# A four-stage graph and memory network on one core: 22 gather slots, 16-bit adjacency, scores and y through ScalarE

## The chip, the cores and the metric

The kernel runs on one core of a Trainium2 chip. The metric is the device time of one execution in microseconds; a kernel's figure is the median of its runs. The engines are called TensorE (PE), VectorE (DVE), ScalarE (ACT), GpSimd (POOL) and SyncE (SP) here, with the profile's short names in brackets.

## What is computed

There are 1250 nodes with 512 features and 21,250 directed edges, self loops among them. Four layers follow each other, each on a layer norm of x and added to x:

```python
x = x + L0_gnn(norm(x))     # graph convolution, batch norm, gelu
x = x + L0_ffn(norm(x))     # product-key memory, below
x = x + L1_gnn(norm(x))     # agg = A^T (x / sqrt(deg_out)); agg / sqrt(deg_in) @ W + b
x = x + L1_ffn(norm(x))     # one of 8 expert matrices per node

# product-key memory: 8 heads, 256 keys in each of two halves
q = (x @ Wq + bq).reshape(-1, 8, 128)
s1, s2 = q[..., :64] @ keys[:, 0].T, q[..., 64:] @ keys[:, 1].T
s1t, i1 = top_k(s1, 8); s2t, i2 = top_k(s2, 8)
scores, best = top_k(s1t[..., :, None] + s2t[..., None, :], 8)   # of 64 sums
indices = (i1 * 256 + i2)[best]                                   # 64 rows a node
inner = einsum("bd,bhkd->bhk", x, w_down[indices])
out = einsum("bhk,bhkd->bd", relu(inner) * softmax(scores), w_up[indices])
```

All of it is float32. The tables `w_down` and `w_up` have 65,536 rows each.

## The kernel before, in words

The nodes are padded to 1280 and stand as ten tiles of 128 partitions. The program of each engine is written out by hand, and semaphores alone join them. An engine works its own list in order, so an instruction that waits holds everything behind it on that engine.

**First graph layer.** The 0/1 counts of the adjacency are built on the chip from the edge lists into `AT` (ten tiles of 128 x 1280 float32). TensorE multiplies by it (L1212), then by the layer's weights (L1257); ScalarE takes the four output blocks out of PSUM (L587), and the two accumulators `acc` alternate between blocks. VectorE makes the batch norm's statistics, ScalarE the gelu.

**Memory layer.** For each node tile a *search* finds 64 row numbers a node, and then 64 *gathers* fetch the rows. Each gather is one indirect DMA that GpSimd issues (L472): 128 rows of 4096 bytes, the down and the up row of a table entry side by side, into one of 16 slots in the tile `big`. Two slots make a *group*; a tile has 32 groups (`NG`), and the ring holds 8 groups (`RING`). In each group VectorE waits for the landing and multiplies the down halves with y, the normed tile (L1015, one instruction for product and sum, whose two inputs `big` and `y` both lie in SBUF); ScalarE makes a diagonal matrix of the result (L649); TensorE multiplies the diagonal with the up halves and adds up in PSUM (L1325) and then raises `grp_done`. GpSimd reuses a slot when `grp_done` has passed its group (L468). ScalarE has four diagonal buffers (`DB`), so its group n waits for TensorE's group n-4 (L645).

**What runs beside it.** While the groups of tile i run, the same lists carry the search of tile i+1 and, by its early steps, of tile i+2. A table of group numbers, relative to the start of the searched tile, says when each engine does a step: y's statistics at -14 and y itself at -11 on VectorE, its transposition on TensorE at -10, queries at -9, -7, -5, -3 (L1285), scores of the eight heads at -6 to 4 (L1295). ScalarE copies queries out of PSUM at -8, -6, -4, -2 (L620), one group after TensorE. VectorE takes the eight largest of each half and their places straight from PSUM at -4 to 6 (L906, L909), two groups after TensorE; then it merges the halves and writes the row numbers `idx` at group 13, or 24 for tile 1, whose search is 11 groups late (`LATE`). GpSimd waits for `idx` before a tile's first gather.

**Second graph layer, interleaved.** When a tile's sum is complete, VectorE adds it to x (L879), norms the row (L893) into `gt`, and TensorE multiplies it with the tile's row of `AT` in 12 *units* (L1303, 4 feature blocks x 3 column chunks), one every second group; VectorE adds each unit into `outT` three groups later (L900). The last tile's 12 units come after the last group. Behind them come the weights of the second graph layer (L1350) and the experts, which use `big` and `AT` anew.

## Time and profile before

| | us |
|---|---|
| median of 3 runs | 1493.34 (1491.04 to 1497.67) |
| the profiled execution | 1490.55 |
| its span, first to last instruction | 1488.7 |
| start of the first and of the last gather | 357.3, 1320.2 |
| GpSimd busy with the 640 gathers | 668.1 |
| TensorE, VectorE, ScalarE busy over the span | 1196.9, 983.6, 430.4 |

Busy time counts an engine's instructions, not its waits. "Idle before" is the time that the engine stood ahead of an instruction, and what ended it; "issue" stands for a cost of the engine's own sequencer, "remote" for a releaser that the profile has no name for. A DMA share is the mean busy share of the core's 16 DMA engines; it can pass 1 a little. PEclk is TensorE's granted clock, 1.00 for 2.4 GHz and 0.50 for 1.2 GHz.

### The profile page before, as it was taken

The numbers are of one execution on the slowest core, as the hardware profiler recorded it, in microseconds if no ns is written. First come the engines' busy times: TensorE is split into PE (matmuls) and PEld (weight loads), VectorE is DVE, ScalarE is ACT, GpSimd is POOL, SyncE is SP. The second block draws the span as 40 slices with busy tenths as digits, with TensorE's granted clock in tenths as the row PEclk, the third lists the DMA queues.
The fourth block names the chain that finished last, engine by engine and source line by source line (L and its number), as shares of the span: only waits on it lengthen the run. The fifth ranks groups of instructions, "written<-read, shape, count | busy, mean of one in ns | idle before, by whom it ended". The sixth has DMA issues, their size and how long they took to land.

```text
span 1488.7 us, 16404 instructions
## 1 busy us (share of the span) xinstructions
PE 1196.9 (80%) x3844; PEld 573.8 (39%) x3845; DVE 983.6 (66%) x2823; ACT 430.4 (29%) x1129; POOL 713.9 (48%) x706
## 2 busy tenths in 40 slices
PE   0887799964878798887888889878898897779197
PEld 0444455542424343342443434434334243334043
DVE  4787880126687968959679598595895976555311
ACT  2667700025222332322223223222232222210010
POOL 2000000003677766767767677576676777642212
PEclk9999999975999999999999999999999999989689
DMA  9300000003999999999989999899999999975343
GB/s 350 120 1 1 0 1 0 1 0 118 339 347 329 353 367 354 351 338 364 372 292 353 339 340 369 304 365 356 336 353 332 354 362 375 359 259 214 150 152 107
DMA packets 105765, 378.76 MB, mean 254 GB/s; under 512 B 11824, under 2 KB 11826, under 8 KB 104536
## 3 DMA queue, kind: packets, MB, share of 16 engines
q0 software_dynamic: 94720, 343.40, 62.6%
q1 hardware_dynamic: 10968, 34.48, 6.3%
q8 instruction: 30, 0.49, 0.1%
q14 instruction: 47, 0.39, 0.1%
HBM read 359.53 MB, written 19.41 MB: 255 GB/s over the span
## 4 chain that ended last, share of the span: by engine, by line
PE 37%; DVE 24%; issue 11%; POOL 9%; another core or an unknown queue 6%; DMA 4%; DVEq 4%; ACT 4%; ACTq 1%; POOLq 0%; SPq 0%
PE tr L1325 11%; DVE big L1015 10%; POOL big L472 9%; PE acc L1212 6%; PE acc L1192 5%; PE acc L1285 3%; DVE topi L909 3%; PE acc L1303 3%; PE tr L1374 3%; PE tr L1350 2%; PE acc L1257 2%; DVE top L906 2%; DVE outT L756 2%; DMA big<-in_wdu,idx 2%
## 5 line engine op out<-in xcount | busy, mean ns | idle before, releaser
L472 POOL DMA_INDIRECT big<-in_wdu,idx x640 | 668.1, 1044 | 643.0 <-DVE idx L954 347.4
L1325 PE MATMUL tr<-big,diag 128*128 128x512 f32 x1280 | 625.1, 619 | 120.5 <-ACT diag L649 73.0
L1015 DVE CUSTOM_DVE_ANT_0 big<-big,y,prob 128x512 f32<-128x512 f32 x640 | 449.9, 746 | 62.1 <-DMA big<-in_wdu,idx 49.1
L1325 PEld LDWEIGHTS tr<-big,diag 128*128 128x128 f32 x1280 | 234.8, 194 | 433.7 <-issue 307.2
L649 ACT ACTIVATE diag<-ident,inner 128x128 f32<-128x128 f32 x640 | 219.4, 394 | 496.8 <-DVE inner L1015 298.0
L1192 PE MATMUL acc<-outT,diag 128*128 x612 | 121.4, 350 | 39.5 <-DVE outT L756 18.2
L1303 PE MATMUL acc<-AT,gt 128*128 128x512 f32 (+1 forms) x240 | 110.7, 547 | 32.8 <-issue 13.9
L906 DVE MAX8 top<-acc 128x8 f32<-128x256 f32 x160 | 60.8, 421 | 109.1 <-PE acc L1295 59.9
L756 DVE TENSOR_SCALAR outT<-big 128x1280 f16 x204 | 97.9, 547 | 35.1 <-PE acc L1192 30.5
L900 DVE TENSOR_TENSOR outT<-outT,acc 128x512 f32<-128x512 f32 (+1 forms) x120 | 69.8, 584 | 60.3 <-remote 43.7
L1192 PEld LDWEIGHTS acc<-outT,diag 128*128 x612 | 59.7, 98 | 98.0 <-issue 73.1
L1285 PEld LDWEIGHTS acc<-yT,qk 128*128 128x128 f32 x640 | 85.1, 208 | 26.7 <-issue 25.6
L1285 PE MATMUL acc<-yT,qk 128*128 128x128 f32 x640 | 85.9, 292 | 4.5 <-issue 2.7
L1212 PE MATMUL acc<-AT,big 128*128 128x512 f32 (+1 forms) x240 | 84.6, 513 | 0.0
L1303 PEld LDWEIGHTS acc<-AT,gt 128*128 128x128 f32 x240 | 41.7, 194 | 97.4 <-issue 93.4
L620 ACT ACTIVATE qT<-acc,par 128x128 f32<-128x128 f32 x80 | 25.0, 364 | 176.5 <-remote 82.2
L541 ACT ACTIVATE gt<-big 128x128 f16 x204 | 64.7, 387 | 20.3 <-PE acc L1192 14.6
L909 DVE FIND_INDEX8 topi<-top,acc 128x8 uint32<-128x256 f32 x160 | 65.8, 423 | 0.3 <-issue 0.3
L1295 PE MATMUL acc<-qk,qT 64*128 64x256 f32 x320 | 57.5, 438 | 4.9 <-DVEq L911 4.9
L1212 PEld LDWEIGHTS acc<-AT,big 128*128 128x128 f32 x240 | 45.4, 190 | 37.9 <-issue 37.3
L1135 DVE TENSOR_SCALAR pick<-x 128x1 int32<-128x1 f32 x14 | 2.2, 154 | 78.4 <-PE tr L1374 78.4
L1015 DVE DVE_READ_ACCUMULATOR2_ANT inner<- 128x1 f32 x640 | 51.8, 81 | 0.0
(213 smaller groups left out, 737.8 us busy)
## 6 DMA issues: line engine op xcount, KB each, us to landing
sorted_rows<-big SPq DMA_DIRECT2D x8, 1280.0 KB, 17.5
big<-in_wdu,idx POOLq DMA_INDIRECT x640
big<-in_we SPq DMA_DIRECT2D x8, 1024.0 KB, 13.9
x<-sorted_rows SPq DMA_DIRECT2D x14, 512.5 KB, 3.5
x<-in_x SPq DMA_DIRECT2D x1, 2304.0 KB
qk<-in_wq SPq DMA_DIRECT2D x1, 2048.0 KB, 19.8
big<-in_w0t SPq DMA_DIRECT2D x1, 1024.0 KB, 27.8
qk<-in_keys SPq DMA_DIRECT2D x1, 1024.0 KB, 19.5
```

The source lines that it names most:

```text
L472: pool.indirect_dma_start(out=k.big[:, slot * 2 * D:(slot + 1) * 2 * D], out_offset=None, in_=k.wdu_d, in_offset=bass.IndirectOffsetOnAxis ...
L649: ins = act.activation(k.diag[:, c * P:(c + 1) * P], k.ident[:, :], ACT.Relu, scale=k.inner[:, j:j + 1])
L756: dve.tensor_scalar(k.ohs[:, bass.ds(half + c * NPAD, NPAD)], k.iota[:, t * P:t * P + NPAD], k.key[:, bass.ds(q * BPS + c, 1)], None, ALU. ...
L900: dve.tensor_tensor(piece, piece, k.G[bank][:, 0:n], ALU.add).then_inc(k.g_used, 1)
L906: dve.max(k.top[:, c * HK + h * 8:c * HK + h * 8 + 8], k.S[h % 2][c][:, 0:NK])
L909: dve.max_index(k.topi[:, c * HK + h * 8:c * HK + h * 8 + 8], k.top[:, c * HK + h * 8:c * HK + h * 8 + 8], k.S[h % 2][c][:, 0:NK])
L1015: ins = dve.tensor_tensor_reduce(out=k.big[:, slot:slot + D], in0=k.big[:, slot:slot + D], in1=k.y[:, (i % 3) * D:(i % 3 + 1) * D], scale= ...
L1192: ins = pe.matmul(acc[:, c0:c0 + n], k.ohb[:, bass.ds(quarter + b * P, P)], k.ohs[:, bass.ds(half + b * NPAD + c0, n)], start=begin and b ...
L1212: return pe.matmul(k.acc[s][:, c0:c0 + n], k.h0[:, t * D + f * P:t * D + (f + 1) * P], k.AT[:, t * NPAD + c0:t * NPAD + c0 + n], start=(t ...
L1285: ins = pe.matmul(k.Q[:, (h % 4) * P:(h % 4 + 1) * P], k.wq[:, f * H * P + h * P:f * H * P + (h + 1) * P], k.yT[:, f * P:(f + 1) * P], sta ...
L1303: pe.matmul(k.G[bank][:, 0:n], k.h1[:, f * P:(f + 1) * P], k.AT[:, j * NPAD + c0:j * NPAD + c0 + n], start=True, stop=True).then_inc(k.g_r ...
L1325: ins = pe.matmul(k.O[i % 2], k.diag[:, c:c + P], k.big[:, slot:slot + D], start=(g == 0 and s == 0), stop=(g == NG - 1 and s == GS - 1))
```

## The change

**Slots.** `RING` goes from 8 to 11 groups, 22 slots: 16 in `big` as before and six in the upper half of `AT`. To free that half, the counts in `AT` (without the self loops, which VectorE now takes off ahead of the gathers) are copied by ScalarE to 16-bit integers in the lower half (`few`), before the output projection's blocks are taken out of PSUM; GpSimd waits for this (`few_ready`) before its ninth group. The descriptor scratch of the indirect DMAs is halved to 8192 bytes a partition.

**Units.** ScalarE widens a chunk of the counts to float32 again (`widen`) three groups ahead of the units that use it (one group ahead for the last). Tiles 0 to 7 are taken in pairs, two matmuls summed in PSUM per unit, so VectorE adds 72 units instead of 120, three to six groups later; the first 12 are copies.

**y.** VectorE only makes the factor and the shift (`y_inv`); ScalarE writes y to SBUF for the transposition and, at group 2 of the tile before, to a PSUM bank of its own, from which VectorE's row products read it. The same split holds for the row norm ahead of the units (`x_inv`, `x_norm`).

**Scores.** TensorE writes both halves of a head to one pair of banks; ScalarE copies them to SBUF (`copy_scores`), and VectorE searches there, with its maxima in one group and their places in the next.

**Order.** The table becomes three: `FIRST` for tiles 0 and 1, `SECOND` for tile 2, `STEADY` for the others. In `STEADY` queries come at -28, -20, -12, -4, scores every fourth group from -24, ScalarE's copies four groups behind each, VectorE's maxima seven groups behind the scores, and `idx` at group 19 (20 in `SECOND`; 25 in `FIRST`, which copies one group behind).

```diff
-RING = 8
+RING = 11
-UNITS = [(f, c0, n) for f in range(FT) for c0, n in CHUNKS]
+UNITS = [(f, c0, n) for c0, n in CHUNKS for f in range(FT)]
-Y_STATS, Y_NORM = -14, -11
-HEADS = (-4, -3, -1, 0, 2, 3, 5, 6)
-BEST, PLACE, CODES, MATCH, ROWS, INDEX, SOFTMAX = 8, 9, 10, 11, 12, 13, 15
-Y_ROOT, Y_FLIP, Y_COPY = -13, -10, -9
-QUERIES = (-9, -7, -5, -3)
-Q_COPY = (-8, -6, -4, -2)
-SCORES = (-6, -5, -3, -2, 0, 1, 3, 4)
+class Places:
+    def __init__(self, y_stats, y_inv, y_norm, y_copy, y_keep, queries, q_lag, scores, s_lag, m_lag, sums):
...
+        self.queries, self.q_copy = queries, [q + q_lag for q in queries]
+        self.s_copy = [s + s_lag for s in scores]
+        self.maxes = [s + s_lag + m_lag for s in scores]
+        self.finds = [s + s_lag + m_lag + 1 for s in scores]
+        self.match, self.rows, self.index, self.exps, self.softmax = sums + 4, sums + 5, sums + 6, sums + 5, sums + 11
+STEADY = Places(-36, -32, -32, -28, 2, [8 * c - 28 for c in range(4)], 4, [4 * h - 24 for h in range(H)], 4, 3, 13)
+FIRST = Places(-6, -4, -3, -1, 1, [0, 2, 6, 8], 1, [2 * h + 2 for h in range(H)], 1, 1, 19)
+SECOND = Places(-28, -23, -21, -18, 2, [-18, -13, -9, -4], 4, [3 * h - 14 for h in range(H)], 3, 2, 14)
+UNIT_TILES = [(0, 1), (2, 3), (4, 5), (6, 7), (8,), (9,)]
...
+    k.S = k.acc[1][:, 0:1024].rearrange("p (c n) -> p c n", c=2)
+    k.slot = [k.big[:, s * 1024:(s + 1) * 1024] for s in range(16)]
+    k.slot += [k.AT[:, NT * NPAD // 2 + s * 1024:NT * NPAD // 2 + (s + 1) * 1024] for s in range(RING * GS - 16)]
+    k.few = k.AT[:, 0:NT * NPAD // 2].bitcast(I16)
+    k.Y = [banks[2], banks[5]]
...
 (GpSimd)
-            r = g % RING
-            pool.wait_ge(k.grp_done, i * NG + g + 1)
+            n = i * NG + g
+            r = n % RING
+            pool.wait_ge(k.grp_done, n + 1)
+            if n == 8:
+                pool.wait_ge(k.few_ready, 1)
...
 (ScalarE)
+    for t in range(NT):
+        act.wait_ge(k.unlooped, t + 1)
+        act.activation(k.few[:, t * NPAD:(t + 1) * NPAD] if t else k.few0, k.AT[:, t * NPAD:(t + 1) * NPAD], copy)
+        act.drain()
+    act.activation(k.few[:, 0:NPAD], k.few0, copy).then_inc(k.few_ready, 1)
...
+    def keep_y(i):
+        act.activation(k.Y[i % 2], k.x[:, i * D:(i + 1) * D], ACT.Identity, bias=k.yco[:, i % 2 * 2 + 1:i % 2 * 2 + 2],
+                       scale=k.yco[:, i % 2 * 2:i % 2 * 2 + 1]).then_inc(k.y_kept, 1)
+    def copy_scores(i, h):
+        act.wait_ge(k.s_ready, i * H + h + 1)
+        if i * H + h >= 2:
+            act.wait_ge(k.topk_done, i * H + h - 1)
+        act.activation(k.sc[h % 2].rearrange("p (c n) -> p c n", c=2), k.S[:, :, 0:NK], copy).then_inc(k.sc_ready, 1)
+    def widen(q):
...
+        for s, j in enumerate(UNIT_TILES[q // 3]):
+            at = (q % 2) * 1024 + s * 512
+            ins = act.activation(k.wide[:, at:at + n], k.few[:, j * NPAD + c0:j * NPAD + c0 + n], copy)
...
 (VectorE)
-    def top_head(i, h):
-        dve.wait_ge(k.s_ready, i * H + h + 1)
...
-            dve.max(k.top[:, c * HK + h * 8:c * HK + h * 8 + 8], k.S[h % 2][c][:, 0:NK])
+    def maxes(i, h):
+        dve.wait_ge(k.sc_ready, i * H + h + 1)
+        for c in range(2):
+            dve.max(k.top[:, c * HK + h * 8:c * HK + h * 8 + 8], k.sc[h % 2][:, c * NK:(c + 1) * NK])
...
                 ins = dve.tensor_tensor_reduce(
-                    out=k.big[:, slot:slot + D], in0=k.big[:, slot:slot + D],
-                    in1=k.y[:, (i % 3) * D:(i % 3 + 1) * D],
+                    out=row, in0=row, in1=k.Y[i % 2],
...
 (TensorE)
     def scores(i, h):
         pe.wait_ge(k.qT_done, i * H + h + 1)
-        pe.wait_ge(k.topk_done, max(i * H + h - 1, 0))
+        if i * H + h:
+            pe.wait_ge(k.sc_ready, i * H + h)
...
-    nc = _bacc.Bacc("TRN2", target_bir_lowering=False, num_devices=1)
+    nc = _bacc.Bacc("TRN2", target_bir_lowering=False, num_devices=1, dynamic_dma_scratch_size=8192)
```

On ScalarE, in the second tile's groups, the search of the next tile stood like this: `yT` is the transposed y, `qT` a pair of query heads, each pair of `diag` rows one group.

```order
L613 ACTIVATE yT<-acc 128x512 [waits yt_ready]
L649 ACTIVATE diag<-ident,inner 128x128 [waits grp_done,inner_ready]
L649 ACTIVATE diag<-ident,inner 128x128
L620 ACTIVATE qT<-acc,par 128x128 [waits s_ready,q_ready]
L620 ACTIVATE qT<-acc,par 128x128
L649 ACTIVATE diag<-ident,inner 128x128 [waits grp_done,inner_ready]
L649 ACTIVATE diag<-ident,inner 128x128
L649 ACTIVATE diag<-ident,inner 128x128 [waits grp_done,inner_ready]
L649 ACTIVATE diag<-ident,inner 128x128
L620 ACTIVATE qT<-acc,par 128x128 [waits q_ready]
```

Now, further on in the gather stage (`h1bc` is the normed row for the units, `pick` one of the two score copies, `sm` the softmax's exponentials):

```order
L697 ACTIVATE h1bc<-x,hco 128x512 [waits hco_ready]
L736 ACTIVATE diag<-ident,inner 128x128 [waits grp_done,inner_ready]
L736 ACTIVATE diag<-ident,inner 128x128
L675 ACTIVATE qT<-acc,par 128x128 [waits s_ready,q_ready]
L675 ACTIVATE qT<-acc,par 128x128
L682 ACTIVATE pick<-acc 128x512 [waits topk_done,s_ready]
L736 ACTIVATE diag<-ident,inner 128x128 [waits grp_done,inner_ready]
L736 ACTIVATE diag<-ident,inner 128x128
L736 ACTIVATE diag<-ident,inner 128x128 [waits grp_done,inner_ready]
L736 ACTIVATE diag<-ident,inner 128x128
L702 ACT_TABLE_LOAD
L702 ACTIVATE sm<-sm 128x64 [waits exp_in]
```

A query copy stands at every eighth group instead of every second, and score copies and norms stand between the diagonals; what each waits for was made four groups earlier by TensorE's list, instead of one.

On VectorE the search of one head stood like this between the row products (L1015, with the row that reads its sum):

```order
L1015 ISA big,inner<-big,y,prob 128x512 [waits landed3]
L1015 ISA inner 128x1
L1015 ISA big,inner<-big,y,prob 128x512
L1015 ISA inner 128x1
L906 MAX top<-acc 128x8 [waits s_ready]
L906 MAX top<-acc 128x8
L909 MAX_INDEX topi<-top,acc 128x8 x2
```

and now:

```order
L1003 MAX top<-pick 128x8 [waits sc_ready]
L1003 MAX top<-pick 128x8
L1116 ISA big,inner<-big,acc,prob 128x512 [waits landed4]
L1116 ISA inner 128x1
L1116 ISA big,inner<-big,acc,prob 128x512
L1116 ISA inner 128x1
L1008 MAX_INDEX topi<-top,pick 128x8 x2
```

VectorE no longer waits for TensorE's `s_ready` but for ScalarE's `sc_ready`, the places of the maxima stand one group later, and the row products read `acc` (y in PSUM) beside `big`.

## Rows read from the trace of the kernel before

**Rows 1.** The page: first line, and the gathers' group (busy us, mean ns).
```profile
span 1488.7 us, 16404 instructions
...
L472 POOL DMA_INDIRECT big<-in_wdu,idx x640 | 668.1, 1044 | 643.0 <-DVE idx L954 347.4
```

**Rows 2.** Busy time by stretches, one tile of gathers in each.
```profile
core 0: us, PE busy (x) PEld busy (x) DVE busy (x) ACT busy (x) POOL busy (x), PEclk, DMA share, GB/s
...
454.80:549.70 94.90, 82.19 (x265) 38.37 (x264) 76.86 (x236) 29.48 (x80) 70.07 (x65) 1.00 0.94 344
549.70:644.30 94.60, 82.16 (x254) 37.36 (x254) 74.88 (x235) 27.57 (x79) 65.67 (x65) 1.00 0.97 357
...
739.30:841.00 101.70, 81.18 (x235) 38.02 (x236) 75.07 (x235) 27.57 (x78) 66.61 (x65) 0.92 0.92 338
```

**Rows 3.** Who GpSimd waited for, whole run (us in total, times, longest us).
```profile
POOL big L472 <- PE tr L1325: 69.1, 55, 3.7
...
POOL big L472 <- remote: 45.6, 25, 3.7
```

**Rows 4.** One line's instructions, L472: duration in ns, min, median and max.
```profile
L472 POOL DMA_INDIRECT big<-in_wdu,idx x640: 932/942/2600, 357.3 to 1320.2; - x160
```

**Rows 5.** Timeline near 608 and 644 us, GpSimd and VectorE (start us, us; idle before).
```profile
606.51 1.22 DVE L952 TENSOR_REDUCE iab<-pick 128x128 f32<-128x1024 f16 x1
...
607.50 0.94 POOL L472 DMA_INDIRECT big<-in_wdu,idx  x1 [0.30 <-issue]
...
608.62 0.75 DVE L1015 CUSTOM_DVE_ANT_0 big<-big,y,prob 128x512 f32<-128x512 f32 x1
608.75 1.44 POOL L472 DMA_INDIRECT big<-in_wdu,idx  x1 [0.30 <-issue]
...
644.26 0.94 POOL L472 DMA_INDIRECT big<-in_wdu,idx  x1 [0.30 <-issue]
...
650.74 0.76 DVE L906 MAX8 top<-acc 128x8 f32<-128x256 f32 x2 [10.64 <-remote]
```

**Rows 6.** Busy time by stretches around 740 us, same columns as rows 2.
```profile
732.00:744.00 12.00, 5.51 (x27) 2.96 (x25) 2.23 (x7) 0.15 (x1) 7.37 (x8) 0.88 1.02 404
740.00:750.00 10.00, 4.90 (x11) 2.84 (x12) 3.70 (x11) 1.78 (x6) 3.92 (x5) 0.55 0.86 317
```

**Rows 7.** Timeline from 732 to 746 us, TensorE, ScalarE and VectorE.
```profile
732.15 1.95 PE L1285 MATMUL acc<-yT,qk 128*128 128x128 f32 x16
...
735.75 0.70 PE L1295 MATMUL acc<-qk,qT 64*128 64x256 f32 x4
...
743.85 0.63 ACT L620 ACTIVATE qT<-acc,par 128x128 f32<-128x128 f32 x2 [13.52 <-remote]
744.07 0.77 DVE L906 MAX8 top<-acc 128x8 f32<-128x256 f32 x2 [8.92 <-remote]
...
745.10 3.78 PE L1325 MATMUL tr<-big,diag 128*128 128x512 f32 x4 [7.59 <-ACT diag L649]
```

**Rows 8.** Who waited for whom, 380 to 1290 us, same columns as rows 3.
```profile
ACT qT L620 <- remote: 82.2, 11, 13.5
...
DVE top L906 <- remote: 44.8, 7, 10.6
```

**Rows 9.** Groups of instructions of ScalarE, whole run (busy us, mean ns).
```profile
L550 ACT ACTIVATE AT<-acc 128x1280 f32<-128x1280 f32 x10 | 12.4, 1238 | 21.1 <-PE acc L1203 21.1
...
L613 ACT ACTIVATE yT<-acc 128x512 f32<-128x512 f32 x10 | 6.0, 596 | 25.2 <-remote 10.7 <-issue 9.3 <-PE acc L1277 5.2
```

**Rows 10.** Timeline of the output projection, TensorE and ScalarE.
```profile
275.78 33.74 PE L1257 MATMUL acc<-big 128*128 128x512 f32 x96
...
292.77 1.30 ACT L587 ACTIVATE outT<-acc,par 128x1250 f32<-128x1250 f32 x1 [6.74 <-PE acc L1257]
```

**Rows 11.** Timeline behind the last gather, VectorE and TensorE.
```profile
1331.98 0.69 DVE L879 TENSOR_TENSOR x<-x,tr 128x512 f32<-128x512 f32 x1 [3.04 <-PE tr L1325]
...
1335.14 3.94 PE L1303 MATMUL acc<-AT,gt 128*128 128x512 f32 x6 [3.20 <-DVE gt L893]
```

More of the change, by code:

```diff
@@ L640, in tile @@
                 x_root(i - 1)
-            for j, at in at_search(i, g):
-                search_step(j, at)
+            if i and g == X_NORM:
+                x_norm(i - 1)
+            for j, at, place in at_search(i, g):
+                search_step(j, at, place)
             n = i * NG + g
+            if n in WIDEN:
+                widen(WIDEN[n])
             act.wait_ge(k.inner_ready, n + 1)
@@ L662, in act_program @@
     x_root(NT - 1)
+    x_norm(NT - 1)
+    for q in range(3 * PAIRED + 3, 3 * PAIRED + 6):
+        widen(q)
     with act.Fori(0, NT) as t:
@@ L1020, in tile @@
             ins.then_inc(k.inner_ready, 1)
-    for at in range(Y_STATS, SOFTMAX + 1):
-        search_step(0, at)
+    for g in range(FIRST.y_stats, FIRST.softmax + 1):
+        search_step(0, FIRST, g)
     for i in range(1, NT):
@@ L1297, in scores, with unit @@
         ins.then_inc(k.s_ready, 1)
-    def unit(j, u, bank, ahead):
-        f, c0, n = UNITS[u]
-        pe.wait_ge(k.ht_ready, j + 1)
-        pe.wait_ge(k.g_used, max(j * NU + u - ahead, 0))
-        pe.matmul(k.G[bank][:, 0:n], k.h1[:, f * P:(f + 1) * P], k.AT[:, j * NPAD + c0:j * NPAD + c0 + n],
-                  start=True, stop=True).then_inc(k.g_ready, 1)
-    def search_step(i, at):
-        if at == Y_FLIP:
+    def unit(n):
+        f, c0, cols = UNITS[n % NU]
+        tiles = UNIT_TILES[n // NU]
+        pe.wait_ge(k.ht_ready, tiles[-1] + 1)
+        if n:
+            pe.wait_ge(k.g_used, n - 1 if n > TWO_BANKS else n)
+        q = n // FT
+        pe.wait_ge(k.wide_ready, q + 1)
+        for s, j in enumerate(tiles):
+            at = (q % 2) * 1024 + s * 512
+            ins = pe.matmul(k.G[n % 2 if n >= TWO_BANKS else 0][:, 0:cols], k.h1[j % 3][:, f * P:(f + 1) * P],
+                            k.wide[:, at:at + cols], start=(j == tiles[0]), stop=(j == tiles[-1]))
+        ins.then_inc(k.g_ready, 1)
@@ L1308, in search_step @@
+    def search_step(i, at, g):
+        if g == at.y_flip:
             flip_y(i)
-        if at in QUERIES:
-            queries(i, QUERIES.index(at))
-        if at in SCORES:
-            scores(i, SCORES.index(at))
+        if g in at.queries:
+            queries(i, at.queries.index(g))
+        if g in at.scores:
+            scores(i, at.scores.index(g))
     def tile(i):
         for g in range(NG):
-            for j, at in at_search(i, g):
-                search_step(j, at)
-            if i and g in UNIT_MM:
-                unit(i - 1, UNIT_MM.index(g), 0, 0)
+            for j, at, place in at_search(i, g):
+                search_step(j, at, place)
@@ L1331, in pe_program @@
     pe.sem_inc(k.grp_done, RING)
-    for at in range(Y_FLIP, SCORES[-1] + 1):
-        search_step(0, at)
+    for g in range(FIRST.y_flip, FIRST.scores[-1] + 1):
+        search_step(0, FIRST, g)
     for i in range(1, NT):
@@ L1336, in pe_program @@
     pe.wait_ge(k.x1_done, NT)
+    for g in range(FIRST.y_flip, 0):
+        search_step(1, FIRST, g)
     for i in range(NT):
@@ L1341, in pe_program @@
     for u in range(NU):
-        unit(NT - 1, u, u % 2, 0 if u == 0 else 1)
-    pe.wait_ge(k.g_used, NT * NU)
+        unit((PAIRED + 1) * NU + u)
+    pe.wait_ge(k.g_used, (PAIRED + 2) * NU)
     pe.wait_ge(k.x2_done, NT)
```

232 lines of the change are left out of this document (143 added, 89 removed).

## The prediction

> **What bounds the kernel now.** I read the page first, then busy time by stretches, then who waited for whom, then the timeline where a stretch looked odd. The profiled execution took 1490.55 us around a span of 1488.7 us [rows 1]; it stands 2.8 us below the median of the three runs, 1493.34 us, and I add that at the end.
>
> The row gathers own most of the span. GpSimd issues the first at 357.3 us and the last at 1320.2 us [rows 4]: 962.9 us for 639 steps, 1.507 us per gather, 96.4 us per tile of 64. A gather moves 128 rows of 4096 bytes, 524,288 bytes. Stretches that hold one tile each show 344, 357 and 338 GB/s at a DMA share of 0.94, 0.97 and 0.92 [rows 2]: the best tile takes 94.6 us, a bad one 101.7 us. By its share the DMA looks full, so the first question is whether there is anything left to win. There is: in the 12 us from 732 us the engines carry 404 GB/s [rows 6], and at that rate a gather costs 524,288 / 404,000 = 1.298 us. Share and rate do not move together: from 0.94 to 1.02 the rate grows from 344 to 404. A queue that is always fed is worth up to 0.209 us per gather, 134 us in all.
>
> Who lets the queue run dry? GpSimd can issue every 0.942 + 0.30 = 1.242 us at the median [rows 4, 5], but two things hold it up. (a) Its mean is 1.044 us [rows 1], 0.102 above the median, 65 us over 640 gathers. The timeline shows where: the gather that starts under VectorE's one-input TENSOR_REDUCE and the one beside an idle VectorE take 0.94 us; the one that starts under the row products of L1015, which read two operands from SBUF, takes 1.44 us [rows 5]. (b) It stands without a free slot: 69.1 us behind L1325 in 55 waits and 45.6 us behind an unnamed releaser in 25 [rows 3]; 80 of the 0.30 us issue times are in these, so about 91 us are true waits. A slot comes free when TensorE has finished its group.
>
> Why do slots come late? The timeline at 732 us answers it. TensorE's queries matmuls run from 732.15 for 1.95 us and the scores from 735.75 for 0.70 us. ScalarE, which only waits for the queries, goes on at 743.85 us after 13.52 us of idleness; VectorE, which waits for the scores, at 744.07 after 8.92 us; nothing else stood between [rows 7]. So TensorE's completion reached its readers 7 to 10 us after the matmuls had ended, while the DMA ran at 1.02. TensorE in turn stood until 745.10, waiting for the diagonal that ScalarE had not made. After that idleness the granted clock is 0.55 in the stretch from 740 us, mostly the lower of its two levels (1.2 GHz), and the rate 317 GB/s [rows 6]. Over most of the gather stage such unnamed releasers cost ScalarE's query copies 82.2 us in 11 waits and VectorE's maxima 44.8 us in 7 [rows 8]. These two reads of TensorE's results, one and two groups behind it, stop the whole chain in order: the engine that waits also holds the next group's work.
>
> **The change, part by part.**
>
> *Lag.* From tile 3 on ScalarE reads queries and scores four groups after TensorE made them (three or four for tile 2, one for tile 1), VectorE takes the maxima three groups later still, and the unit sums come three to six groups behind (three before). Four groups are 4 x 96.4 / 32 = 12.0 us, more than the longest hold seen. ScalarE's diagonals already required TensorE's group four back, so the late reads ask for nothing that the next line does not ask for. This removes most of the 127 us of idleness above from ScalarE and VectorE; it becomes time only through the slots.
>
> *Slots.* 22 instead of 16: at 1.298 us per gather the ring covers 28.6 us instead of 20.8. That covers a 10 us hold as well as the trip from landing to the end of the matmuls.
>
> *y through PSUM.* The row products read y from PSUM, so they have one SBUF operand left. I take 0.942 us for GpSimd then, with 1.044 as the other end; 0.942 + 0.30 = 1.242 lies below the DMA's 1.298, 1.044 + 0.30 = 1.344 above it. The Trainium skill (SBUF — State Buffer, "Who interferes with whom") says that a VectorE instruction with two SBUF inputs keeps out a GpSimd instruction that reads SBUF, and one with a single SBUF input does not; by it the end is 0.942. The sum below needs neither end, since it lies above both.
>
> *Work moved to ScalarE.* Per tile: eight score copies of 512 columns at about 0.596 us [rows 9], y twice and x once at about the same, and the widening of 1250 columns: 4.8 + 1.8 + 1.4 = 8 us. ScalarE is busy 27.6 us of 94.6 [rows 2], so about 36 of 88 afterwards. It stays covered as long as no single insertion makes TensorE wait: the largest, two query copies and a score copy, is 0.63 + 0.60 us, against a group period of 2.75 us. VectorE loses 0.55 us for y, 0.64 for x and half the adds (six of twelve per tile), and gains two tiny operations: from 75 busy us to about 70 [rows 2]. At nothing.
>
> *TensorE.* The same matmuls, in other places. Its 82.2 busy us in the best tile [rows 2] is the cap that lies nearest to the DMA's 64 x 1.298 = 83.1 us. Busy time there counts overlaps, so it is an upper bound of its need.
>
> *Ahead of the gathers.* Eleven copies of 1280 columns to 16 bits go on ScalarE before the four evictions of the output projection: 11 x 1.238 = 13.6 us [rows 9] from about 277.5 us, the projection having begun at 275.78. The first eviction then ends near 292.5 us, about when the third output block wants its bank (the second eviction began at 292.77) [rows 10]: 0 to 2 us, I take 1.5. In the first tile's search the score bank is single: copy and scores alternate while heads are few; 1 to 4 us, I take 2.5. Together +4. *After the last gather:* one more small VectorE operation, the row norm on ScalarE and the first widening ahead of the unit matmuls that now start 3.16 us after the last add to x (1331.98 to 1335.14) [rows 11]: +1, bounds 0 and 2.
>
> *First tile boundary.* Tile 1's index is ready at group 25, while a ring of 11 would want it at group 21. Four groups of lead are lost once, and tile 0 keeps lags of one group for tile 1's search: I charge 5 us, bounds 0 and 12.
>
> *The gather rate.* The stage goes from 1.507 us per gather to somewhere between 1.469 (the best present tile, 357 GB/s held throughout) and 1.298. GpSimd, TensorE and the DMA then have caps within 4 us per tile, and holds go on; three nearly equal stages in a row do not reach the cap of one. I take the middle of the two rates, 380.5 GB/s: 1.378 us per gather, 88.2 us per tile, 880.5 us, a gain of 82.
>
> Sum: 1490.55 - 82 + 5 + 4 + 1 = 1418.6, with the 2.8 us to the median **1421 us**, 4.8% less. The part's own ends: 357 GB/s (938.6 us) gives 1479, 404 GB/s (829.4 us) 1370, both with all of the small terms.
>
> **The rivals.**
>
> *Full queue.* All slot waits go and the DMA runs at 404 GB/s: 1370 us, 1362 with the small terms at their low bounds, and up to 1385. For it: the 12 us stretch at full rate. Against: it needs GpSimd at 0.942 and TensorE busy 82 of 83 us.
>
> *The memory caps the gather.* The present rate may be nearly all that random rows give over long stretches: none of these tiles is above 357 GB/s, though its share is 0.97 [rows 2]. Then the stage stays at 358 or so: 640 x 1.464 = 937 us, 26 gained, 10 given back: 1477 us, or 1472 if the small terms are half. The Trainium skill (SBUF — State Buffer, "Summary: rules for kernel authors") tells to count on about 358 GB/s for HBM to SBUF, and this is the rule that speaks against the change; the 404 GB/s over 12 us exceeds it, so I don't make it the likeliest.
>
> *No change.* The larger ring is used up by the index place and the rate stays 348 GB/s; the small terms and a few us from GpSimd cancel: 1486 to 1500.
>
> *The holds grow (slower).* TensorE's completions came late when the DMA was saturated. If they stay late for as long as it is saturated, more slots only lengthen the hold: 22 x 1.298 = 28.6 us against a lead of four groups, 12 us. Then every ring-full ends in a stop and a half-clock restart, 2.9 times a tile instead of about once. A tile with such a stop costs 101.7 - 94.6 = 7.1 us more [rows 2]: 94.6 + 2.9 x 7.1 = 115, less 6.5 for GpSimd, 109 us; nine tiles 12.3 us longer each, 110 us, and 10 of small terms: about 1613 us. It decides as soon as holds regularly outlast 12 us. For it: the hold in rows 7 ended just when the DMA ebbed. Against: none seen lasts over 10 us, and gathers kept landing at full rate around it.
>
> **How the numbers follow.** Forecast 0.55, full queue 0.13, memory cap 0.13, no change 0.09, slower 0.10. Faster than 0.5% (below 1486; 0.5% is about what a measurement of this kernel can tell from no change): 0.55 + 0.13 + 0.13 = 0.81; same 0.09; slower 0.10. The range runs from the full queue's low bound, 1362, to the forecast's own high end, 1479, which holds the memory cap too; outside lie the last two rivals, 0.19.
>
> **What would show it.** Right: GpSimd's mean near 0.95 us; ScalarE's query copies and VectorE's maxima with hardly any idle time before them; DMA share 0.97 to 0.99 and about 380 GB/s per tile; tiles of 86 to 91 us from tile 2 on; first gather near 361 us. Wrong: GpSimd still above 1.04 us; tiles near 95 us at 358 GB/s with a share of 1; long idle stretches of ScalarE's diagonals behind TensorE's groups, with the clock at 0.5 (half) in each ring-full. If the stage gains and the total does not, the loss lies ahead of 357 us or behind 1320 us.

## The result, and the profile after

The changed kernel takes 1473.33 us (median of 10 runs, 1468.79 to 1478.70) against 1491.45 us of the kernel before on the same chip: ratio 0.9892, 95% interval 0.986 to 0.9923. It is faster by 1.1% where 4.8% was forecast. The profiled execution took 1475.06 us around a span of 1473.2 us.

The page of the kernel after answers to [rows 1], with ScalarE's diagonals added (columns: busy us, mean ns, then idle before and what ended it):

```profile
span 1473.2 us, 16428 instructions
...
L511 POOL DMA_INDIRECT big<-in_wdu,idx x466 | 440.0, 944 | 584.8 <-DVE idx L1056 345.8
...
L736 ACT ACTIVATE diag<-ident,inner 128x128 f32<-128x128 f32 x640 | 218.2, 393 | 500.6 <-remote 163.2
...
L511 POOL DMA_INDIRECT AT<-in_wdu,idx x174 | 166.1, 955 | 97.0 <-issue 47.6
```

GpSimd's gathers went from a mean of 1044 ns to 944 and 955 ns, as forecast. Its stretches, one tile of gathers each, answer to [rows 2]:

```profile
355.80:460.20 104.40, 83.86 (x295) 45.35 (x296) 64.34 (x208) 43.17 (x111) 61.57 (x64) 0.81 0.88 321
460.20:553.30 93.10, 77.64 (x236) 35.28 (x235) 71.91 (x245) 36.09 (x95) 60.85 (x64) 0.94 0.95 352
...
646.40:740.00 93.60, 84.63 (x258) 39.56 (x258) 68.97 (x224) 34.17 (x91) 60.94 (x64) 0.96 0.96 361
...
833.50:926.90 93.40, 83.65 (x253) 39.41 (x252) 70.49 (x229) 34.75 (x93) 60.54 (x64) 0.96 0.96 357
```

The first tile takes 104.4 us, the others some 93.2 us (1.456 us per gather, 360 GB/s), where 88.2 was forecast. Apart from the first, the share is at 0.95 to 0.97 (1.02 where the DMA ran at 404 GB/s, [rows 6]) and TensorE's granted clock below 1, so the stage isn't limited by a queue that is always fed. Who waited for whom, whole run (us in total, times, longest), answers to [rows 3] and [rows 8]:

```profile
ACT diag L736 <- remote: 163.2, 32, 12.3
...
ACT diag L736 <- PE tr L1433: 75.5, 28, 8.6
...
POOL big L511 <- PE tr L1433: 60.2, 33, 3.7
...
ACT qT L675 <- remote: 55.5, 16, 7.4
...
POOL big L511 <- remote: 51.8, 19, 4.3
...
POOL AT L511 <- remote: 35.2, 12, 3.7
```

ScalarE waits less at the query copies than before, but at its diagonals 163.2 us for a releaser without a name and 75.5 us for TensorE's group four back (10.3 and 3.6 us in the kernel before). GpSimd's gathers take 62.0 us less than before (606.1 against 668.1), but it waits longer for slots: the groups shown sum to 147.2 us, those of [rows 3] to 114.7. A *post* is the rise of the semaphore by which an engine tells that a result is there. The timeline of one such wait, on TensorE, GpSimd, ScalarE and VectorE (start us, us; idle before):

```profile
792.57 1.95 PE L1385 MATMUL acc<-yT,qk 128*128 128x128 f32 x16
...
795.08 5.42 PE L1433 MATMUL tr<-AT,diag 128*128 128x512 f32 x12
...
798.74 0.75 DVE L1116 CUSTOM_DVE_ANT_0 big<-big,acc,prob 128x512 f32<-128x512 f32 x1
...
803.25 0.94 POOL L511 DMA_INDIRECT big<-in_wdu,idx  x1 [0.31 <-issue]
805.81 0.69 ACT L736 ACTIVATE diag<-ident,inner 128x128 f32<-128x128 f32 x2 [12.28 <-remote]
...
806.55 3.78 PE L1433 MATMUL tr<-big,diag 128*128 128x512 f32 x4 [6.06 <-ACT diag L736]
807.25 0.23 DVE L1033 TENSOR_TENSOR sm<-best 128x64 f32<-128x64 f32 x1 [7.71 <-issue]
807.33 0.63 ACT L675 ACTIVATE qT<-acc,par 128x128 f32<-128x128 f32 x2 [0.82 <-remote]
...
807.68 0.94 POOL L511 DMA_INDIRECT AT<-in_wdu,idx  x1 [3.49 <-remote]
```

The queries matmuls run from 792.57 for 1.95 us; the semaphore that says so rises at 807.30 in the trace, 12.8 us late, and ScalarE copies them at 807.33. The hold that [rows 7] showed is still there, and longer. It ends where GpSimd, which filled the last slot that it knew to be free at 803.25, stands for 3.49 us: of the 20 posts or groups of posts of TensorE that came 9 us late or more, 17 came in such a stop. And it has reached VectorE, whose posts were hardly ever late before (2.2 us at most). The diagonal of 805.81 waited for the row products that ended at 799.5; their semaphore rises at 805.78, 6.2 us late. It is not the rule, though: of the 41 waits above 3 us at the diagonals during the gathers TensorE's semaphore rose last in 27 (149.8 us) and VectorE's in 12 (82.3 us), by the rises that the trace recorded. VectorE itself stands as well. Ten microseconds before another release its smallest instructions, which follow each other at 0.06 to 0.14 us, begin to stand for nothing that the profile names:

```profile
703.57 0.07 DVE L1028 MATCH_VALUE_LOAD pos<-best,pick 128x8 f32 x1
703.63 0.22 DVE L1028 FIND_INDEX8 pos<-best,pick 128x8 uint32<-128x64 f32 x1
...
706.42 0.09 DVE L1028 MATCH_VALUE_LOAD pos<-best,pick 128x8 f32 x1 [1.17 <-issue]
...
707.84 0.23 DVE L1028 FIND_INDEX8 pos<-best,pick 128x8 uint32<-128x64 f32 x1 [0.61 <-issue]
...
711.36 0.75 DVE L1116 CUSTOM_DVE_ANT_0 big<-big,acc,prob 128x512 f32<-128x512 f32 x1 [1.36 <-issue]
```

The idle time before them is put down to "issue", 0.6 to 1.4 us each, and the row products of 711.36 us come late for ScalarE, which waited 9.3 us for them.

That posts and not work are missing shows best at GpSimd's own stops. Between 460 and 1200 us it stands 46 times for more than 1 us. In 43 of them TensorE had ended the group whose slot GpSimd waits for before GpSimd stopped, by 4.9 us at the median (by the modelled ends of its matmuls); in the kernel before that was so in 22 of 41. The commonest distance between two stops is 16 gathers, though there are 22 slots.

Where the forecast's sum differs, by its terms (us; the sums are those of the two profiled executions):

| term | forecast | measured | from |
|---|---|---|---|
| ahead of the gathers | +4 | -1.6 | first gather 357.3, now 355.8 |
| gathers, first to last start | -82 and +5 | -21.7 | 962.8, now 941.1 (first tile 104.4, 11.2 above the others) |
| behind the last gather | +1 | +7.8 | span less its start: 168.5, now 176.3 |
| sum | -72 | -15.5 | 1490.55, now 1475.06 |

Behind the last gather the ring's stock is what costs. VectorE's last sum into x now starts 22.7 us after the last gather, before 11.8 ([rows 11]):

```profile
1296.87 0.94 POOL L511 DMA_INDIRECT big<-in_wdu,idx  x1 [0.30 <-issue]
...
1319.56 0.69 DVE L973 TENSOR_TENSOR x<-x,tr 128x512 f32<-128x512 f32 x1 [1.32 <-PE tr L1433]
```

Gathers that were issued earlier only lay landed: at the end TensorE had that many more groups to work off. With 16 slots (the first experiment below) the stretch behind the start of the last gather takes 165.1 us instead of 176.3.

### The profile page after: what moved, and what is told of

Same layout as the page of the kernel before. It is cut to its first block, busy times and chain, and to the rows that moved or that the text cites. A ratio compares the mean times of both kernels' runs of the same rounds, so it can differ in the third digit from the quotient of the medians.

```text
span 1473.2 us, 16428 instructions
## 1 busy us (share of the span) xinstructions
PE 1206.7 (82%) x3844; PEld 590.0 (40%) x3845; DVE 934.1 (63%) x2771; ACT 517.0 (35%) x1280; POOL 651.7 (44%) x706
## 3 DMA queue, kind: packets, MB, share of 16 engines
q0 software_dynamic: 94720, 343.40, 62.6%
## 4 chain that ended last, share of the span: by engine, by line
PE 42%; DVE 30%; issue 13%; ACT 5%; another core or an unknown queue 3%; DVEq 3%; DMA 2%; ACTq 1%; POOL 1%; POOLq 0%; SPq 0%
PE tr L1433 17%; DVE big L1116 12%; PE acc L1312 6%; PE acc L1292 5%; PE acc L1410 4%; DVE AT L1116 4%; DVE topi L1008 3%; PE tr L1484 3%; PE tr L1460 2%; PE acc L1385 2%; DVE top L1003 2%; DVE outT L846 2%; PE acc L1396 1%; PE acc L1357 1%
## 5 line engine op out<-in xcount | busy, mean ns | idle before, releaser
L511 POOL DMA_INDIRECT big<-in_wdu,idx x466 | 440.0, 944 | 584.8 <-DVE idx L1056 345.8
L1433 PE MATMUL tr<-big,diag 128*128 128x512 f32 x932 | 460.6, 633 | 60.3 <-issue 34.0
L736 ACT ACTIVATE diag<-ident,inner 128x128 f32<-128x128 f32 x640 | 218.2, 393 | 500.6 <-remote 163.2
L1116 DVE CUSTOM_DVE_ANT_0 big<-big,acc,prob 128x512 f32<-128x512 f32 x466 | 323.4, 738 | 4.5 <-issue 3.1
L1433 PEld LDWEIGHTS tr<-big,diag 128*128 128x128 f32 x932 | 180.4, 201 | 296.8 <-issue 256.2
L511 POOL DMA_INDIRECT AT<-in_wdu,idx x174 | 166.1, 955 | 97.0 <-issue 47.6
L1433 PE MATMUL tr<-AT,diag 128*128 128x512 f32 x348 | 173.5, 632 | 16.2 <-issue 14.3
L1116 DVE CUSTOM_DVE_ANT_0 AT<-AT,acc,prob 128x512 f32<-128x512 f32 x174 | 121.2, 740 | 2.8 <-issue 2.8
L1433 PEld LDWEIGHTS tr<-AT,diag 128*128 128x128 f32 x348 | 67.7, 201 | 101.3 <-issue 93.4
L1410 PE MATMUL acc<-wide,h1bc 128*128 128x512 f32 (+1 forms) x144 | 64.5, 541 | 16.6 <-issue 16.6
L580 ACT ACTIVATE gt<-big 128x128 f16 x204 | 64.7, 387 | 19.6 <-PE acc L1292 14.3
L1410 PE MATMUL acc<-wide,gt 128*128 128x512 f32 (+1 forms) x96 | 46.8, 584 | 12.4 <-issue 8.0
## 6 DMA issues: line engine op xcount, KB each, us to landing
big<-in_w0t SPq DMA_DIRECT2D x1, 1024.0 KB, 27.2
```

Of the source, the lines that this page charges most:

```text
L511: pool.indirect_dma_start(out=k.slot[r * GS + s], out_offset=None, in_=k.wdu_d, in_offset=bass.IndirectOffsetOnAxis(ap=k.idx[i % 2][:, j:j ...
L580: act.activation(k.far[:, bass.ds(half + b * P, P)], k.iota[:, NPAD + t * P:NPAD + (t + 1) * P], ACT.Abs, bias=k.neg[:, bass.ds(q * BPS + ...
L736: ins = act.activation(k.diag[:, c * P:(c + 1) * P], k.ident[:, :], ACT.Relu, scale=k.inner[:, j:j + 1])
L1116: ins = dve.tensor_tensor_reduce(out=row, in0=row, in1=k.Y[i % 2], scale=k.prob[:, (i % 2) * HK + j:(i % 2) * HK + j + 1], scalar=0.0, op0 ...
L1410: ins = pe.matmul(k.G[n % 2 if n >= TWO_BANKS else 0][:, 0:cols], k.h1[j % 3][:, f * P:(f + 1) * P], k.wide[:, at:at + cols], start=(j == ...
L1433: ins = pe.matmul(k.O[i % 2], k.diag[:, c:c + P], row, start=(g == 0 and s == 0), stop=(g == NG - 1 and s == GS - 1))
```

## The experiments

All ratios are to the kernel before on the same chip; "16 slots" is the changed kernel with `RING = 8`, where the freed half of `AT` holds what an experiment adds. Tiles are counted from the start of one tile's first gather to the next one's. Two numbers go through all runs. One is how late TensorE's results become known, worked out from the trace as the time from the end of the last queries matmul of a pair of heads to the rise of its semaphore, for the 23 to 29 rises recorded in the middle of the gather stage. The other is VectorE's idle time put down to "issue", summed from its waits between 460 and 1200 us (1150 for the last row).

| kernel | queries known late: median, longest (us) | VectorE idle by "issue" (us) | time per tile (us) |
|---|---|---|---|
| before | 0.02, 9.7 | 18.4 | 94.6 to 101.6 |
| after | 8.8, 12.8 | 134.7 | 91.9 to 94.1 |
| half the bytes | 9.3, 12.8 | 129.1 | 91.6 to 93.1 |
| 16 slots | 7.9, 12.7 | 81.4 | 91.7 to 94.6 |
| 16 slots, y in SBUF | 7.1, 12.1 | 59.4 | 91.0 to 93.0 |
| 16 slots, consecutive rows | 6.4, 12.7 | 89.1 | 92.2 to 97.7 |
| 16 slots, memset of 256 columns | 2.5, 13.1 | 27.2 | 92.7 to 93.5 |
| 16 slots, plain DMAs from SyncE | 0.01, 0.02 | 0.8 | 75.1 to 86.2 (mean 82.7) |

The tiles are those between the first and the last.

### Is it slots, or the memory?

```diff
-RING = 11
+RING = 8
```

> The changed kernel with 16 slots instead of 22, all else the same. Holds: the ring is full earlier and the stop of 3.4 us beyond the normal issue comes every 10 gathers instead of every 16: 1.257 + 0.34 = 1.60 us per gather, 102 us per tile, total about 1550; if holds get shorter with the ring, 1485 to 1510 (the kernel before, with 16 slots, took 1.507 us). Memory: the rate stays at 360 GB/s, total within 1470 to 1480.

Measured: 1460.39 us, ratio 0.9856 (0.9813 to 0.99). Sixteen slots are not slower than 22: the tiles stay at 92 us, the first takes 99.2 us instead of 104.4, and VectorE stands less. Neither number of the holds theory came; the rate stayed at some 360 GB/s, as the memory rival said, though the total fell below its 1470.

```diff
-out=k.slot[r * GS + s], out_offset=None, in_=k.wdu_d,
+out=k.slot[r * GS + s][:, 0:D], out_offset=None, in_=k.wdu_d.rearrange("n (c d) -> (n c) d", c=2),
...
-row = k.slot[(n % RING) * GS + s][:, D:2 * D]
+row = k.slot[(n % RING) * GS + s][:, 0:D]
```

> Each gather fetches 2048 bytes a row instead of 4096 (the table seen as twice as many rows of 512, and TensorE adds up the half that VectorE has written, so the memory layer's numbers are other ones). GpSimd issues as closely as before, the DMA has half the work. Holds: the DMA's share is about 0.6, TensorE's posts come within 1 us, ScalarE's waits for them vanish, the stage runs at GpSimd's or TensorE's own pace, 81 to 86 us per tile, total 1370 to 1410. Issue: posts stay up to 10 us late and GpSimd stops as often as now, tiles above 90 us. Memory: as holds, so this run tells only holds from issue.

Measured, with 22 slots: 1467.03 us. Busy time of one stretch, then who waited, whole run:

```profile
560.00:660.00 100.00, 84.50 (x256) 40.30 (x256) 71.54 (x238) 35.92 (x96) 66.88 (x71) 0.93 0.63 184
```

```profile
ACT diag L736 <- remote: 128.6, 28, 11.4
...
ACT qT L675 <- remote: 106.3, 22, 10.8
...
POOL big L511 <- remote: 69.1, 24, 3.9
```

The DMA is busy 0.63 of the time at 184 GB/s, and the late posts and the tiles are those of the changed kernel. So the memory's rate is not the limit, and a full DMA is not what holds the posts: both the memory rival and the holds theory in its first form fall, and what came is what the rival "issue" forecast. Nor is it a backlog of gathers that have been issued and not begun: taking the packets in their order, a gather's first one starts 1.8 us after its issue here (median; at most 2.6), against 3.9 us in the changed kernel, and the posts are as late. With 16 slots and with half the bytes, too, two stops of GpSimd are most often 16 gathers apart, which then take some 23 us; four of these are a tile's 92 to 93 us.

### Does GpSimd's pace matter?

```diff
 ).then_inc(k.landed[r], 16)
+pool.memset(k.pace[:, :], 0.0)
+pool.drain()
```

> The changed kernel, with a small memset and a drain on GpSimd behind every gather. GpSimd's step should go from 0.944 + 0.31 = 1.257 us to about 1.38 (a memset of 128 columns took 0.20 us, one of 512 0.52, so 32 columns about 0.12), slower than the 1.298 us at which the full DMA takes a gather. Theory 'holds' (TensorE's posts are held while the DMA is kept full, until GpSimd has run out of slots and the DMA ebbs; then 16 gathers are issued in a run and 3.7 us are lost): the DMA never fills up, posts come within 1 us, hardly any slot waits, tiles of 88 to 89 us, total 1425 to 1440. Rival 'memory' (360 GB/s is what random rows give over long stretches): tiles stay at 93 us, total 1470 to 1480. Rival 'issue' (posts are held by GpSimd's own back-to-back issuing, not by the DMA's load): holds stay while gathers follow each other so closely; each cycle gets longer by 16 x 0.12 = 2 us, tiles near 100 us, total 1510 to 1550.

> The same memset and drain once per group of two gathers: GpSimd's step about 1.257 + 0.06 = 1.32 us, just above the DMA's 1.298. Holds: the DMA stays nearly full, so holds are rarer and shorter than now but not gone: 1430 to 1465, and if it is slow enough to end them, tiles of 85 us and 1400 to 1410. Memory: 1470 to 1480. Issue: 1490 to 1510.

Measured: 3661.65 us and 2852.29 us, ratios 2.47 and 1.92. The pause was no 0.12 us: GpSimd's timeline in the first shows that the drain waits 3.7 us more behind each gather.

```profile
999.21 0.95 POOL L512 DMA_INDIRECT AT<-in_wdu,idx  x1 [3.76 <-issue]
1000.16 0.14 POOL L516 MEMSET pace<- 128x32 f32 x1
1003.99 0.95 POOL L512 DMA_INDIRECT big<-in_wdu,idx  x1 [3.70 <-issue]
```

As tests of a small pause they failed. They show one thing: with gathers 4.9 us apart, or pairs 7.3 us apart, no post came later than 0.03 us. The pauses were then made without a drain, with the semaphore of an older memset:

```diff
+if n >= 8:
+    at = (n * GS + s) % 32 * 32
+    if n >= 16:
+        pool.wait_ge(k.paused, (n - 16) * GS + s + 1)
+    pool.memset(k.spare[:, at:at + 32], 0.0).then_inc(k.paused, 1)
```

> The run with 16 slots, and a memset of 32 columns (0.14 us) on GpSimd behind every gather from the ninth group on, without a drain. Step about 1.257 + 0.14 = 1.40 us against 1.445 us per gather on the mean with 16 slots. Theory 'backlog' (TensorE's posts are held while GpSimd issues gathers faster than they are taken up, so that a backlog of started gathers stands: 3.9 us from issue to first packet in the changed kernel, 1.64 us where gathers are far apart and posts were 0.03 us late at most): the backlog stays small, posts come within 1 us, tiles of 89.6 to 91 us, ratio to before 0.965 to 0.977. Rival 'stop' (only a stop of GpSimd of some 3 us lets the posts through, however it issues between): holds stay, each gather costs 0.14 us more, tiles of 100 us, ratio 1.03.

> The same with a memset of 256 columns, about 0.31 us: step 1.57 us. Backlog: posts on time, no slot waits, the stage at GpSimd's step, 100 to 101 us per tile, total 1525 to 1545. Stop: holds stay and come on top, over 108 us per tile, total above 1590.

> 16 slots and a memset of 160 columns (0.25 us) behind every gather; by the 32- and the 256-column memsets (steps of 1.257 and 1.435 us) the step is 0.945 + 0.25 + 0.165 = 1.36 us. If holds fade as soon as GpSimd leaves a few tenths between gathers, the stage runs at this step: tiles of 87 to 88 us, ratio 0.945 to 0.96. If holds stay as frequent as at 1.435 us (TensorE's query posts 6 us late at the upper quartile), slot waits come back: tiles of 90 to 92.5 us, ratio 0.970 to 0.985.

> The same with 208 columns, 0.29 us, step 1.40 us. Holds fade: tiles of 89.6 to 90.5 us, ratio 0.962 to 0.972. Holds stay: 91.5 to 93 us, ratio 0.975 to 0.985, the same as the single run with 256 columns (1451.9 against 1482.6, 0.979).

Measured: 1461.97 us (0.987, 0.9816 to 0.9925) with 32 columns, 1457.25 (0.9847, 0.98 to 0.9894) with 160, 1458.93 (0.985, 0.9802 to 0.9898) with 208, and 1451.86 in the single run with 256. A memset of 0.14 us vanished in the 0.30 us between gathers, so the first run tests nothing. The others leave steps of 1.355, 1.394 and 1.434 us (medians; 1.243 without a pause), the last seen here:

```profile
800.12 0.94 POOL L513 DMA_INDIRECT big<-in_wdu,idx  x1 [0.17 <-issue]
801.06 0.33 POOL L521 MEMSET AT<- 128x256 f32 x1
801.55 0.95 POOL L513 DMA_INDIRECT big<-in_wdu,idx  x1 [0.16 <-issue]
```

At 1.434 us GpSimd hardly waits for slots any more, and 64 x 1.434 = 91.8 us is nearly the whole tile. Late posts get rarer with the pause (medians 5.4, 3.0, 2.5 us), but the tiles stay at 91 to 95 us: a slower issue gives back what shorter holds bring. In the runs with 32 and 256 columns both theories missed, the one that holds fade and the one that only a stop ends them; with 160 and 208 columns the ratios are those forecast for holds that stay.

### What the other parts are worth

```diff
-STEADY = Places(-36, -32, -32, -28, 2, [8 * c - 28 for c in range(4)], 4, [4 * h - 24 for h in range(H)], 4, 3, 13)
+STEADY = Places(-36, -32, -32, -28, 2, [8 * c - 28 for c in range(4)], 1, [4 * h - 24 for h in range(H)], 1, 6, 13)
```

with `SECOND` alike.

> The changed kernel with ScalarE's query and score copies one group behind TensorE instead of four (from tile 2 on; VectorE's maxima stay where they are). Theory 'lag' (the late copies are what the change gains, since a hold of 10 to 12 us no longer stops ScalarE there): ScalarE's waits at the query copies go from 55 to above 150 us, ratio to before 1.00 to 1.02. Rival 'diagonals' (in every hold ScalarE stops at the diagonal that needs TensorE's group four back anyway, 163 us in the changed kernel, so an earlier stop at a copy costs next to nothing): ratio 0.985 to 0.993 as for the changed kernel itself.

Measured: 1513.18 us, ratio 1.0191 (1.012 to 1.0262), ScalarE's waits in this run:

```profile
ACT qT L675 <- remote: 255.5, 29, 14.5
...
ACT diag L736 <- remote: 30.9, 6, 8.9
```

The lag is worth some 3%; without it the change is a loss. The holds are shorter, though: the queries are known 4.7 us late at the median and 9.7 at most, against 8.8 and 12.8 with the lag.

```diff
-k.Y = [banks[2], banks[5]]
+k.Y = [k.AT[:, NT * NPAD // 2 + b * D:NT * NPAD // 2 + (b + 1) * D] for b in range(2)]
```

> The run with 16 slots, y for the row products kept in SBUF by ScalarE instead of in PSUM, all else the same. GpSimd's mean goes back to 1.03 to 1.05 us (two SBUF inputs on VectorE beside it). Backlog: a step of 1.35 instead of 1.257 us makes holds rarer, so that the time stays within 8 us of the 16-slot run: ratio 0.980 to 0.991. If GpSimd's speed was what y in PSUM bought: tiles 5 us longer, ratio 1.01 to 1.02.

Measured: 1451.61 us, ratio 0.9806 (0.9743 to 0.9868), at this GpSimd group:

```profile
L511 POOL DMA_INDIRECT big<-in_wdu,idx x640 | 651.8, 1018 | 619.7 <-DVE idx L1056 346.1
```

y in PSUM made GpSimd's gathers shorter, from 1018 to 944 ns on the mean, and bought no time. The rule of the Trainium skill (SBUF — State Buffer, "Who interferes with whom") by which the end was 0.942 us agrees with these means.

```diff
-DB = 4
+DB = 8
```

> The run with 16 slots and eight diagonal buffers instead of four, so that ScalarE waits for TensorE's group eight back. Holds of 10 to 12 us (four groups) no longer stop ScalarE; posts are as late as before, and GpSimd still runs out of slots. If the time is lost because ScalarE, TensorE and VectorE stand still within a hold: tiles of 87 to 90 us, ratio 0.955 to 0.972. If the ring alone sets the cycle: no change, ratio 0.983 to 0.989.

Measured: 1458.72 us, ratio 0.9853 (0.9796 to 0.9909): no change against 16 slots with four buffers. The buffers did take a wait away: with four of them TensorE's group four back ended 17 waits of more than 1 us at the diagonals (64.7 us together), with eight a single one (1.0 us). The time did not follow, so ScalarE's standing there is not what costs it.

### The cause: the gather instruction itself

```diff
+rows = slice(s * 64, s * 64 + 64)
-out=k.slot[r * GS + s], out_offset=None, in_=k.wdu_d,
-in_offset=bass.IndirectOffsetOnAxis(ap=k.idx[i % 2][:, j:j + 1], axis=0),
+out=k.big[rows, r * 2048:(r + 1) * 2048], out_offset=None, in_=k.wdu_d.rearrange("(n c) d -> n (c d)", c=2),
+in_offset=bass.IndirectOffsetOnAxis(ap=k.idx[i % 2][0:64, j:j + 1], axis=0),
```

> 16 slots; the two gathers of a group fetch 64 rows of 8192 bytes each instead of 128 of 4096 (two neighbouring rows for each of 64 numbers, into the upper and the lower half of the partitions), so bytes and gathers are the same, the descriptors half; other rows are fetched than the reference wants. If TensorE's posts are held by the descriptors that GpSimd writes: posts come within 2 us at the upper quartile, GpSimd's step or its stops get shorter, tiles of 82 to 88 us, total 1370 to 1420. If they are held by the gather instructions as such, whatever they write: holds of 10 us as now, tiles of 92 to 93 us, total 1450 to 1470.

Measured: 1882.14 us. Its gathers landed so late that GpSimd stood for slots between them, 631.2 us in all, and posts were on time (median 0.01 us); as gathers far apart have no holds, this says nothing on descriptors. Then GpSimd was taken out of it, or kept with plain DMAs:

```diff
-pool.indirect_dma_start(
-    out=k.slot[r * GS + s], out_offset=None, in_=k.wdu_d,
-    in_offset=bass.IndirectOffsetOnAxis(ap=k.idx[i % 2][:, j:j + 1], axis=0),
-).then_inc(k.landed[r], 16)
+row = (n * GS + s) * 97 % 512 * P
+sp.dma_start(k.slot[r * GS + s], k.wdu_d[row:row + P, :]).then_inc(k.landed[r], 16)
```

> 16 slots; SyncE instead of GpSimd fetches the rows, with 640 plain DMAs of 128 consecutive table rows of 4096 bytes each (the same bytes per slot, waits and semaphores; the rows are not the ones the reference wants). Theory 'GpSimd' (posts of TensorE and VectorE are held, and VectorE is slowed, only while GpSimd issues gathers closely): posts within 1 us, ScalarE's unnamed waits gone, VectorE's small instructions at their 0.13 us step, tiles of 83 to 88 us (TensorE's 81.6 busy us in a tile, or the DMA's 83), total 1370 to 1420. Rival 'load' (any stream of 370 to 400 GB/s into SBUF does it): holds as now, tiles of 92 to 93 us, total 1450 to 1470.

> The same plain DMAs of consecutive rows, issued by GpSimd on its own queue. If it is GpSimd's issuing as such: holds as now, tiles of 92 to 93 us. If it is only what an indirect DMA makes GpSimd do: as with SyncE, 83 to 88 us. Load: 92 to 93 us.

Measured: 1362.16 us with SyncE, 1361.73 with GpSimd. Two of eight like stretches of the first, then ScalarE's waits in it:

```profile
460.00:550.00 90.00, 84.13 (x267) 38.38 (x266) 77.73 (x259) 40.61 (x105) 0.00 (x0) 1.00 1.03 409
...
730.00:820.00 90.00, 84.97 (x263) 40.06 (x262) 76.45 (x246) 38.11 (x100) 0.00 (x0) 1.00 1.03 409
```

```profile
ACT diag L732 <- DVE inner L1112: 471.6, 297, 2.9
...
ACT qT L671 <- PE acc L1381: 16.6, 6, 3.9
```

The DMA runs at 409 GB/s and a share of 1.03 in four of the eight stretches and never below 396, the clock is at 1.00 (2.4 GHz), no post comes later than 0.03 us, and ScalarE has no wait for an unnamed releaser left. GpSimd's plain DMAs go through the same queue as the gathers, in as many packets (94,720). The Trainium skill (Perfetto Trace Analysis, "Engine Utilization") says that a core which is alone on its memory can pull more than 358 GB/s; these rows agree. One difference to the gathers was left, the consecutive rows:

```diff
+pool.wait_ge(k.few_ready, 1)
+pool.iota(k.order, pattern=[[8 * P, HK]], base=0, channel_multiplier=1)
+pool.drain()
...
-in_offset=bass.IndirectOffsetOnAxis(ap=k.idx[i % 2][:, j:j + 1], axis=0),
+in_offset=bass.IndirectOffsetOnAxis(ap=k.order[:, j:j + 1], axis=0),
```

> 16 slots and GpSimd's gathers as they are, but with a fixed list of numbers, so that each gather fetches 128 consecutive rows, as the plain DMAs of the last runs did (the rows are not the ones the reference wants; the search is still made). Theory 'gather' (what an indirect DMA makes GpSimd do holds the posts): posts late by up to 10 us and tiles of 91 to 93 us, total 1445 to 1465. Rival 'random rows' (scattered addresses in the table make the difference to the plain DMAs): posts on time, tiles of 81 to 86 us, total 1360 to 1400.

Measured: 1460.27 us, with these waits of GpSimd for slots and of ScalarE (whole run):

```profile
POOL big L515 <- PE tr L1437: 87.5, 51, 7.5
...
POOL big L515 <- remote: 70.5, 25, 3.6
...
ACT diag L740 <- remote: 43.8, 11, 6.9
```

So it is the indirect DMA on GpSimd, issued closely, that holds the posts; scattered addresses, bytes and plain DMAs from GpSimd don't.

### A version that is faster than both

> 16 slots with y in SBUF once more, beside the changed kernel on one chip, to tell the two apart: ratio to before 0.975 to 0.985, 0.5 to 1.3% below the changed kernel. If the earlier difference was the chip's: both within 0.3% of each other.

> The changed kernel as it is, on the same chip: ratio to before 0.986 to 0.993.

Measured: 1453.14 us, ratio 0.9826 (0.9786 to 0.9865), against 1465.32 us, 0.9911 (0.988 to 0.9941). On one chip 16 slots with y in SBUF are 0.8% faster than the changed kernel. The difference lies in the first tile (95.1 against 100.8 us) and behind the last gather (168.1 against 173.4 us); the tiles between take 90.3 to 93.2 us in both.

## Why the prediction was wrong

The step that failed is that late reads and a larger ring would take away so much of GpSimd's standing that a tile of gathers comes down to 88.2 us. The stops stayed, since gathers issued closely hold the posts that free the slots, and a tile took 93.2 us.

- **Who bounds the stage.** That TensorE's late completions cause the stops was right, and with a lag of one the kernel is slower than before. What failed is the reason seen for them, a full DMA. In [rows 6, 7] the DMA ran at 1.02 while a post was held, and I took the one for the other's cause. Plain DMAs at 1.03 hold nothing; gathers at a share of 0.63 hold as much as at 0.96.
- **The lag** "removes most of the 127 us of idleness": it moved it. Four groups, 12.0 us, were to be "more than the longest hold seen"; with late readers holds grew to 12.8 us and reached VectorE, with a lag of one they stay at 9.7. The unnamed waits at the query copies fell from 82.2 (most of the stage) to 55.5 us; 163.2 and 75.5 us came up at the diagonals, and VectorE's "issue" went from 18.4 to 134.7 us. The late reads were to "ask for nothing that the next line does not ask for": that next line, the diagonal, is where ScalarE stands now, and long waits there were among the prediction's own signs of being wrong.
- **The slots.** The larger ring was said to cover a hold of 10 us. But in 43 of GpSimd's 46 stops the work for the next slot had been done and only its post was missing, and most long holds ended in such a stop. 16 slots are no worse than 22 (queries late by 7.9 and 8.8 us at the median), and the stock of landed gathers came back as 10.9 us behind the last gather, in the term that I had put at 1.
- **The gather rate** is the term that decided. I took the middle of 357 and 404 GB/s, 88.2 us per tile; it stayed at 360 GB/s, 93.2 us, and the stage gained 21.7 us where 82 less 5 were forecast. The middle assumed that waits taken away would feed the queue. They were refilled by the same holds.
- **y through PSUM** did to GpSimd what was said, and the sum rightly put no gain on it: with y in SBUF the kernel was no slower.
- **Small terms.** The first tile cost 11 us instead of 5, and the stretch ahead of the gathers gained 1.6 us instead of losing 4. ScalarE's eleven copies took 14.6 us from 276.76 us, and TensorE waited only 0.92 us for its bank.
- **The rivals.** The time fell where the memory cap had put it (1472 to 1477 us), but that is luck: half the bytes and the plain DMAs exclude its reason. The rival "holds grow" had the mechanism, holds that last until the ring is full; its price was wrong. It put 7.1 us for each stop on top of the old tile, while the change also took away the earlier stops at the query copies and the maxima, so that the tile came out shorter; this last is argued, not tested. "Full queue" (1362 to 1385 us) is what the plain DMAs give: it would have been about right if gathers held nothing.

Open: how a gather holds the posts of other engines, and why variants with gathers end at 92 to 93 us per tile whatever their slots, bytes and pauses. The change also halves the descriptor scratch of the indirect DMAs. No run has the changed kernel with the old size, so it is not shown what the smaller one does to the holds; the kernel before has holds of up to 9.7 us without it. That scattered rows would reach 409 GB/s over long stretches was not tried either.

## What to carry to other kernels

When an engine's completion is seen late by its readers, find out who sends at that moment before giving it a cause: two things that are always there together, here a full DMA and GpSimd's gathers, are told apart only by a run that has one without the other. More buffers help against a wait of fixed length; against one that ends only when their user stops for want of them they buy nothing, and their stock has to be worked off at the end. Reading results several steps late is worth its buffers, but the engine with the fewest of them then takes the wait.
